# Another order of the stages of a turn, with more lag, in the first attention of a transformer kernel

**Trace summary.** How to read it: one execution, slowest core, us unless ns; L and a number is a source line. 1 busy time by engine, 2 the same in 40 slices (tenths; PEclk the granted TensorE clock), 3 DMA queues, 4 the chain that set the end, 5 groups by cost and what they waited for, 6 DMA issues and landing times.

```text
span 638.8 us, 14848 instructions
## 1 busy us (share of the span) xinstructions
PE 551.0 (86%) x3636; PEld 341.8 (54%) x3637; DVE 401.3 (63%) x1151; ACT 344.3 (54%) x1010; POOL 373.7 (58%) x781
## 2 busy tenths in 40 slices
PE   0199999876976999944999999999999999999974
PEld 0166777634653555522565656656656656556531
DVE  6126888735333333213478888888888888888842
ACT  0135888631212444413577677677676776776620
POOL 4205667615761555543257777777767767777543
PEclk9997999767997999985599999999999999999985
DMA  6822222061113222200000000000000000000000
GB/s 185 144 55 62 73 69 67 1 193 45 54 47 40 68 64 66 66 29 21 5 10 18 10 16 8 16 16 8 16 16 8 16 16 9 16 12 4 10 9 8
DMA packets 45037, 25.56 MB, mean 40 GB/s; under 512 B 14895, under 2 KB 42321, under 8 KB 45010
## 3 DMA queue, kind: packets, MB, share of 16 engines
q1 hardware_dynamic: 35090, 19.62, 12.1%
q0 software_dynamic: 2304, 4.74, 2.2%
q10 hardware_dynamic: 7616, 0.88, 1.0%
HBM read 15.74 MB, written 10.10 MB: 40 GB/s over the span
## 4 chain that ended last, share of the span: by engine, by line
PE 50%; DVE 1%; ACT 1%; POOL 1%; issue 1%; DMA 0%; POOLq 0%; DVEq 0%
PE bank L1118 11%; PE bank L1072 11%; PE bank L1063 7%; PE bank L1083 7%; PE bank L1059 3%; PE bank L1092 2%; PE bank L1127 2%; PE bank L1106 1%; PE bank L1050 1%; PE bank L1101 1%; PE bank L1110 1%; DVE picked L1297 1%; PE bank L1046 1%; PE bank L1123 1%; ACT SC L1153 1%; PE bank L1097 1%
## 5 line engine op out<-in xcount | busy, mean ns | idle before, releaser
L1161 ACT ACTIVATE PRT<-bank 77x512 f32<-77x512 f32 x128 | 74.8, 584 | 24.0 <-PE bank L1072 22.1
L1072 PE MATMUL bank<-cst,SC 128*77 128x128 f32 x512 | 83.4, 287 | 0.7 <-ACT SC L1153 0.7
L1118 PE MATMUL bank<-w,xn3T 128*128 128x512 f32 x128 | 75.8, 676 | 2.5 <-DVE picked L1297 2.0
L1072 PEld LDWEIGHTS bank<-cst,SC 128*77 128x77 f32 x512 | 61.2, 154 | 16.2 <-issue 14.8
L1153 ACT ACTIVATE SC<-SC,low 128x77 f32<-128x77 f32 x256 | 67.4, 346 | 1.1
L1229 DVE TENSOR_TENSOR SC<-bank,biasQ 128x616 f32<-128x616 f32 x64 | 51.2, 799 | 19.5 <-PE bank L1063 19.5
L878 POOL DMA_INDIRECT routed<-ys,to x40 | 39.3, 982 | 31.1 <-POOL to L875 28.8
L1083 PE MATMUL bank<-PRT,VP 77*32 77x128 f32 x1024 | 55.4, 289 | 0.0
L1297 DVE TENSOR_TENSOR picked<-bank,OH 128x512 f32<-128x512 f32 x64 | 44.3, 692 | 15.0 <-PE bank L1118 11.6
L1063 PE MATMUL bank<-KB,QT 32*128 32x308 f32 x256 | 53.2, 493 | 0.0
L1236 DVE TENSOR_REDUCE top<-SC 128x8 f32<-128x616 f32 x64 | 50.5, 788 | 1.1
(11 more groups left out here) (214 smaller groups left out, 1282.8 us busy)
## 6 DMA issues: line engine op xcount, KB each, us to landing
sorted_x<-blank SPq DMA_DIRECT2D x10, 258.0 KB, 3.9
xs<-sorted_x SPq DMA_DIRECT2D x40, 64.0 KB, 1.8
X<-in_x SPq DMA_DIRECT2D x4, 512.0 KB, 7.2
wgu<-in_wgu SPq DMA_DIRECT2D x16, 128.0 KB
y<-routed SPq DMA_DIRECT2D x32, 64.0 KB, 1.7
out<-res SPq DMA_DIRECT2D x32, 64.0 KB, 1.6
ctxT<-in_ctxT SPq DMA_DIRECT2D x16, 77.0 KB, 1.9
mask<-in_mask SPq DMA_DIRECT2D x16, 77.0 KB, 2.0
```

The lines of the kernel that those rows point to most:

```text
L1072: last = nc.tensor.transpose(bP[c % 2][0:SK, j * 128:j * 128 + 128], SC[u][:, c * HG + j, :], ident)
L1118: nc.tensor.matmul(bF[:, :], xn3T[u][:, :], w2[:, k * HT:(k + 1) * HT, :], start=True, stop=True).then_inc(s["f"], 1)
L1161: nc.scalar.activation(PT[c % 2][:, :], bP[c % 2][0:SK, :], ACT.Copy if c * HG < HH else ACT.Exp).then_inc(s["pTs"], 1)
```

**Timings so far.**

| | before |
|---|---|
| median of 3 runs | 636.41 us |
| profiled execution | 640.58 us, span 638.8 us |
| TensorE busy over the span | 551.0 us (86%) |
| VectorE, ScalarE, GpSimd busy | 401.3, 344.3, 373.7 us |
| mean granted TensorE clock | 0.92 of full |
| `attend_0` on TensorE | from about 33 us to about 130 us of the span |

**Reference program.**

```python
def _L0_xattn_ref(queries, keys, values, mask, Wq, bq, Wk, bk, Wv, bv, ln_gamma, ln_beta):
    Q = queries @ Wq + bq
    K = keys @ Wk + bk
    V = values @ Wv + bv
    scores = jnp.einsum('bik,bjk->bij', Q, K) / SCALE
    scores = jnp.where(mask == 0, -jnp.inf, scores)
    probs = jax.nn.softmax(scores, axis=-1)
    context = jnp.einsum('bij,bjk->bik', probs, V)
    ...
    return normed * ln_gamma + ln_beta
...
x = x + jnp.tanh(g_xattn[0]) * _L0_xattn_ref(_layernorm(x, axis=-1), ctx_1024, ctx_1024, ...)
x = x + jnp.tanh(g_ffn[0]) * _L0_ffn_ref(_layernorm(x, axis=-1), ...)   # logits = x_ @ router.T
x = x + jnp.tanh(g_xattn[1]) * _L1_xattn_ref(_layernorm(x, axis=-1), ctx_1024, ctx_1024, ...)
x = x + jnp.tanh(g_ffn[1]) * _L1_ffn_ref(_layernorm(x, axis=-1), ...)
```

**Change tried.** Only the four lists of stages in `attend_0` change, in order and in lag. No operation, buffer, wait or semaphore is added or taken away. Since the order and lags change, the unrolled turns at each end of the loop hold other stages than before.

```diff
@@ tensor
             pipeline(pe, NG, [
-                (project, 1), (norm_T, 0), (logits, 6), (probs_T, 2), (norm1_T, 5), (scores, 1), (weigh, 2)])
+                (project, 0), (probs_T, 2), (norm1_T, 6), (norm_T, 0), (weigh, 2), (scores, 1), (logits, 6)])
@@ scalar
             pipeline(act, NG, [
-                (probs_T, 3), (logits, 7), (norm1_T, 6), (norm, 0), (exps, 2), (norm1, 5), (keys, 1),
-                (norm_T, 0)])
+                (norm, 0), (norm1, 7), (exps, 3), (norm_T, 2), (logits, 8), (probs_T, 3), (keys, 1), (norm1_T, 7)])
@@ vector
             pipeline(dve, NG, [
-                (values, 1), (residual, 3), (masked, 1), (attend_stats, 2), (mask_bias, 0)])
+                (values, 1), (masked, 2), (attend_stats, 3), (residual, 4), (mask_bias, 0)])
@@ gpsimd
             pipeline(pool, NG, [
-                (keep, 4), (shifted, 0), (inv_std1, 2), (inv_std0, 1)])
+                (inv_std1, 3), (inv_std0, 1), (keep, 4), (shifted, 0)])
```

**Outcome.** Run time went up by 0.72%.

| | before | changed |
|---|---|---|
| median of 26 runs each | 640.26 us | 645.73 us |
| range | 633.42 to 646.87 | 639.11 to 656.29 |
| ratio | | 1.0072, 95% interval 1.0042 to 1.0102 |
| profiled execution | 640.58 us, span 638.8 us | 638.82 us, span 637.0 us |
| mean granted clock of that execution | 0.922 | 0.922 |

Ten of the 26 runs of the changed kernel lie some 10 us above its others at a still lower clock; the ratios leave such runs out, while medians and ranges count every run. By the ratio the change made the kernel slower by 0.7%, some 4.6 us. The one profiled execution is 1.8 us faster than that of before: it is faster than each of its kernel's 26 runs in the table, so a line-by-line comparison of the two traces alone would have explained a gain.

The account below looks back on a forecast made before the run. TensorE was taken to bound the stretch that changes. From 636.4 us, +2 for waits at the hand-over and -1 in the first turns gave 637.4 us, range 631.5 to 643.

Parts of the forecast that it names:

- TensorE bounds the first attention, and no matmul goes away: First attention's steady turns: TensorE busy 5.00 of 5.00 us, so sixteen turns of its work, about 80 us, stay.
- The hand-over from the transpose of the probabilities over ScalarE's copy to the weighted sum becomes exposed: Each first-attention turn: 0.78 us of transpose and copy against 0.79 us of cover; 0.1 to 0.15 us wait, about +2 us.
- The first turns gain about 1 us: First turns, where TensorE waits at partly half clock: projection one group ahead may save about 1 us.
- The end costs nothing: End of first attention: last group's chain as long as before, one more group outstanding on ScalarE beside it; 0 us.
- The later phases don't change: Phases after the first attention: claimed unchanged, with no term in the sum.
- The strongest way to slower: Sixteen turns: waits cost TensorE full clock, 6.5 us a turn, +24 us, 661 us; slower by over 2% given 0.07.

**Why the prediction was wrong.**

I forecast 637.4 us, the kernel before plus 1 us, all of it inside the first attention. The changed kernel took 645.7 us (median of all 26 runs), a ratio of 1.0072 with an interval of 1.0042 to 1.0102. Of the 8.3 us between the two, 3.9 us lie in the starting point, which was the median of three runs: 26 runs of the kernel before have 640.3 us. The rest is the effect of the change, forecast as +1 us and measured as +4.6 us by the ratio. There the forecast missed both the size and the place.

**The main cause: the changed order's runs get less of TensorE's full clock, and at the same clock neither of two pairs of traces shows the changed order slower.** Two traces, one of each kernel, have a mean granted clock of 0.922: the kernel before spans 638.8 us, the changed one 637.0. Two more have 0.912: 642.7 and 641.6 us. Of the runs that the ratios count and whose clock is known, 7 of 52 of the kernel before and 22 of 26 of the changed one have a clock under 0.9155. (Counting every run but one of before that ran at a clock of 0.559, it is 15 of 62 and 36 of 40.) Below that clock the medians are 642.0 and 642.7 us; between it and 0.9205 they are 639.6 and 640.5; above, 637.0 and 638.6 (the last two classes have only two changed runs each). Giving the kernel before the changed one's mixture of classes moves its mean from 638.7 to 641.3 us, 2.6 of the 4.0 us between the means of these 78 runs. The other 1.4 us lie within the classes and stay open; the kernel before also has 22 of its 52 runs at 0.924 or more and the changed kernel none, and no such run was traced.

Where the full clock is lost differs from run to run. In the two traces at 0.912 most of it is lost in a phase whose code didn't change. The second attention starts at 1.2 GHz after TensorE has idled for 14 us; it gets 2.4 GHz back at about 316 us in the traces at 0.922 and at about 327 us in those at 0.912, though TensorE is busy 5.00 of each 5 us from 305 us on. From the routing on, the late return goes with 4 to 5.5 us more (509.8 against 505.7 us in the kernel before, 509.9 against 504.4 in the changed one). But a low mean clock doesn't prove a late return. The changed kernel with norm1, norm1_T and the logits a turn earlier has a trace at 0.907 whose later phases take 505.7 us, as in the kernel before; its clock is lost in the first attention, where turns of 6.7 to 6.8 us stand among those of 5.2. The changed kernel with the logits behind the projection, at 0.911, lost it in both places: two such turns, and 2.4 GHz back at about 322 us. How the changed kernel's other low runs divide between the two is not shown, and why the new order meets either more often is open. The clock also falls earlier at the end of its first attention, at about 111 to 114 us instead of 119, but no run ties that to what happens 200 us later.

The steps of the forecast, one by one:

- *TensorE bounds the first attention, and no matmul goes away.* Held: busy 5.00 of 5 us before, 4.97 after.
- *The hand-over from the transpose of the probabilities over ScalarE's copy to the weighted sum becomes exposed, 0.1 to 0.15 us a turn, 2 us in all.* The mechanism held, and the size of the wait too: the step ahead of the weighted sum (L466) grew by 0.14 us. The first turns show that it is a wait: whether or not norm1_T's transpose lies between, the weighted sum starts 0.91 to 0.92 us after the transpose of the probabilities, a chain of 0.44 and 0.38 us and its hand-overs. I had missed that the logits' step also grows by 0.10 us, from 0.37 to 0.47, when no transpose stands directly ahead of it; smaller steps both ways leave 0.21 us a turn, 5.19 against 4.98 us. From the sixth group's scores to the last group's, each taken at its first L451 row, the changed order lost 2.3 us (52.04 against 49.77 us in the two traces at clock 0.912).
- *The first turns gain about 1 us.* Mis-sized: they gained 4.7 us. In the same two traces the sixth group's scores (first L451 row) stand at 62.66 instead of 67.39 us, since the projection runs a group ahead and TensorE doesn't fall to the half clock there:

```profile
50.00:55.00 5.00, 5.00 (x22) 3.41 (x22) 4.16 (x18) 1.28 (x5) 3.06 (x9) 0.66 0.20 56
55.00:62.00 7.00, 6.55 (x32) 4.59 (x30) 4.47 (x21) 4.33 (x15) 3.75 (x11) 0.76 0.21 53
```

  (the kernel before), against

```profile
50.00:55.00 5.00, 4.75 (x29) 3.44 (x28) 4.29 (x20) 2.84 (x9) 3.24 (x8) 1.00 0.15 37
55.00:62.00 7.00, 6.72 (x41) 4.81 (x40) 6.02 (x28) 5.08 (x17) 4.23 (x11) 1.00 0.30 79
```

- *The end costs nothing.* From the last scores to the routing's first store it cost 1.2 us (17.02 against 15.78 us). The last scores have no projection ahead of them to cover the exponentials, so TensorE waits, and the clock falls before them; this wait itself counts in the 2.3 us above:

```profile
112.03 0.71 PE L458 MATMUL bank<-cst,P 128*77 128x128 f32 x2 [0.85 <-ACT P L493]
...
115.98 0.70 PE L451 MATMUL bank<-crow,ones 1*128 1x77 f32 x2
```

  (the changed kernel; in the kernel before the last L451 takes 0.44 us). In sum, -4.7 + 2.3 + 1.2: the first attention ends 1.2 us earlier, not 1 us later.
- *The later phases don't change.* This is the step that failed: they were put at nothing because their code stays, but their clock differs from run to run. In the changed kernel's trace at 0.912 the first attention ends 1.4 us earlier than in the trace of before at 0.922 (131.72 against 133.10 us), and the later phases take 4.2 us more (509.9 against 505.7). The forecast had no term for how often either order gets such a run.
- *The strongest way to slower: the wait in each turn costs the clock and gives 661 us.* Not in each turn, but in part. Five traces have the wait of 0.14 us a turn: two of the changed kernel, one of it with spare matmuls ahead of the second attention, and the two edits of it named above. Two of them keep 5.2 us in all steady turns, and three have turns of 6.7 to 6.8 us (one, two and six of them), each some 1.6 us of cost; the three traces with the order of before have no such turn behind 65 us. The forecast priced all sixteen turns or none. With the hand-over alone exposed in the order of before, TensorE waited 0.25 to 0.69 us in each steady turn, its clock dipped again and again, and the kernel took 661.6 us. Whether dips of this kind make the changed kernel's longest runs (14 of its 40 took over 648 us, against 5 of 62 of before) no trace of one shows.

The Trainium skill, "TensorE: Matmul & The Clock Gate", section "What's actually happening", says that a gate sets one of two rates by how busy TensorE has been recently, and that it judges this on a window that runs freely. That TensorE's idle gap ends in the half rate agrees with the traces (0.50 from about 280 us). That it stays there until 317.5 or 328.0 us, with TensorE busy 5.00 of each 5 us from 305 us on, can't be told from how busy the profile shows it. A return that isn't tied to the kernel's own work would fit two runs of one kernel that get it at 317.5 and 328.0 us; the window itself is not in any trace here.

**What to carry to other kernels.**

Where an engine is saturated as here, reordering gained at the start (4.7 us) and cost at the hand-overs (2.3 us): for each hand-over compare what now stands between its two halves with the chain's own length (here 0.8 us of cover against 0.91). A lag raised between a producer and a consumer uses up the double buffer: here it forces the consumer to stand early, and moving it back cost 3.7%. Before explaining a difference under 1% from two traces, sort the runs of both kernels by granted clock and compare traces of the same clock, and then look where in the span the half clock lies, since equal means can hide different places. The profiled run of the slower kernel can be its fastest.

**What the runs showed of the hardware that was not expected.**

- One kernel, two runs: after the same gap TensorE's full clock came back at 317.5 us in one and 328.0 in the other, with 5.00 us busy of each 5 us in the ten before. The two runs differ by 4 us.
- Spare matmuls in the gap kept the clock at 1.00 there, but it fell to 0.50 at 297 to 298 us, when the second attention's first, half-filled turns ran (3.4 to 3.9 us busy of 5), and stayed there for some 31 us. Filling the idle gap moved the half-clock stretch and won no time.
- The cost of the logits' four short matmuls depends on what stands ahead of them: 0.37 us behind a transpose, 0.47 behind other products.
- With TensorE busy 4.97 of 5 us, waiting a little in each turn, its clock dipped to 0.50 for single turns in some runs and not in others: none, one, two or six turns of 6.7 to 6.8 us among those of 5.2. At 5.00 of 5 us none of three traces has one.
